# A second cross attention on TensorE written out for all batches, with its first context fetched and split earlier

### Which function is being tuned?

```python
y_dca, y_main = y[:, -DCA:, :], y[:, :-DCA, :]
kv_dca = (y_dca @ Wkv_dca + bkv_dca).reshape(b, DCA, 2, H, HD)
k_dca, v_dca = _ln(kv_dca[:, :, 0], kn_dca_w, kn_dca_b), kv_dca[:, :, 1]
q = _ln((x @ Wq + bq).reshape(b, s1, H, HD), qn_w, qn_b)
kv = jnp.concatenate([y_main @ Wk + bk, y_main @ Wv + bv], axis=-1).reshape(b, s2, H, 2 * HD)
k, v = _ln(kv[..., :HD], kn_w, kn_b), kv[..., HD:]
ctx = _attn(q, k, v)                  # 16 heads of 16, softmax over 1484 rows
ctx = ctx + _attn(q, k_dca, v_dca)    # the same over 16 rows
return ctx @ Wo + bo
```

### Which lines change?

It writes out all slots of cross_attention(1) on TensorE (the other engines keep their loops); it issues the first context's transfers before the store of x, and splits its first part during the last pair of extra rows; it takes the waits for the last addition to x, for its store and for the memsets from the entry of the stage to the instructions that need them; and it has the second of the last two row tiles written to bank 5 instead of the second half of bank 0.

```diff
@@ -74,7 +74,7 @@
 S_BANKS = ((3, 4), (6, 7))
 PAIRS = H // 2
 ROWS_AT, MIX_AT = (0, 1, 3, 5), (2, 4, 6, 7)
-DCA_ROWS = ((2, 0), (0, D))
+DCA_ROWS, DCA_LAST_ROWS = ((2, 0), (0, D)), ((2, 0), (5, 0))
 EARLY = {14: 0, 18: 1, 21: 2}
 DIFF = (4 * S, W * 2)
 HV = HD + 1
@@ -97,6 +97,11 @@
 
 def wait(eng, step, index):
     eng.wait_ge(step.sem, step.done(index))
+
+
+def dca_rows_at(g, j):
+
+    return (DCA_ROWS if j < NT - G else DCA_LAST_ROWS)[g]
 
 
 def pair(i):
@@ -496,9 +501,9 @@
                         if rows and X == 0:
                             next_rows(b - 1, c)
 
-                for c in range(CT // CHUNK):
-                    part(0, c)
                 if X == 0:
+                    for c in range(CT // CHUNK):
+                        part(0, c)
                     for c in range(CT // CHUNK):
                         part_rows(0, c)
                 parts(0, False)
@@ -538,6 +543,12 @@
             sp.wait_ge(act_whi, 4)
             sp.wait_ge(dve_wlo, 2)
             sp.dma_start(wop_x1[3], a["wop_x1"][:, 3]).then_inc(sp_wop, 16)
+            sp.wait_ge(pe_vd, 8)
+            for c in range(CT // CHUNK):
+                wait(sp, act_chi, (B - 1) * (CT // CHUNK) + c)
+                wait(sp, dve_clo, (B - 1) * (CT // CHUNK) + c)
+                span = slice(c * CHUNK * CR, (c + 1) * CHUNK * CR)
+                sp.dma_start(cxT[:, span], a["ctxT"][0, :, span]).then_inc(sp_cxT[c].sem, 16)
             wait(sp, dve_x, 5 * NT - 1)
             sp.dma_start(x_out, x[0:R, :, :].rearrange("p j d -> p (j d)")).then_inc(sp_xs, 16)
             context(1)
@@ -764,6 +775,9 @@
                 n_rows = rows_in(1, t)
                 wait(pe, act_k1T, b * CT + t)
                 wait(pe, act_t, b * CT + t - 1)
+                if at_first(b) and t == 0:
+                    wait(pe, dve_q1m, NT - 1)
+                    wait(pe, dve_x, 5 * NT - 1)
                 for m in range(2):
                     ins = pe.matmul(PS[0:n_rows, 2 + m, 0:W], keyT[:, t % 3, m, 0:n_rows], Qall[:, b, m, :],
                                     start=True, stop=True)
@@ -776,6 +790,9 @@
                 n_rows = rows_in(1, t)
                 if t == 0:
                     wait(pe, act_un, B + b - 1)
+                if at_first(b) and t == 0:
+                    pe.wait_ge(pool_init, 19)
+                    pe.matmul(PS[:, 4, 0:QW], ident[:, :], un, start=True, stop=True)
                 wait(pe, act_v, b * CT + t)
                 wait(pe, act_p, K)
                 for r in range(4):
@@ -891,9 +908,13 @@
 
                 for u in range(GROUP * CT):
                     slot(0, u)
-                with loop(pe, 1, B // GROUP) as i:
-                    for u in range(GROUP * CT):
-                        slot(i * GROUP, u)
+                if X == 0:
+                    with loop(pe, 1, B // GROUP) as i:
+                        for u in range(GROUP * CT):
+                            slot(i * GROUP, u)
+                else:
+                    for u in range(GROUP * CT, B * CT):
+                        slot(0, u)
                 for u in range(LAST):
                     slot(B, u)
 
@@ -1087,8 +1108,9 @@
             def dca_rows(js):
 
                 for g, j in enumerate(js):
-                    project([DCA.cT[:, g, k] for k in range(KC)], [wo_x1[:, k, :] for k in range(KC)], 2, DCA_ROWS[g][0],
-                            ready=(act_cT, 2 * NT + j), first=DCA_ROWS[g][1])
+                    bank, first = dca_rows_at(g, j)
+                    project([DCA.cT[:, g, k] for k in range(KC)], [wo_x1[:, k, :] for k in range(KC)], 2, bank,
+                            ready=(act_cT, 2 * NT + j), first=first)
 
             def dca_probabilities_T(js):
 
@@ -1135,12 +1157,8 @@
                 if after:
                     dca_queries_T(after)
             dca_rows(js)
-            wait(pe, dve_q1m, NT - 1)
             pe.wait_ge(dve_wlo, 3)
             pe.wait_ge(act_whi, 6)
-            wait(pe, dve_x, 5 * NT - 1)
-            pe.wait_ge(pool_init, 19)
-            pe.matmul(PS[:, 4, 0:QW], ident[:, :], un, start=True, stop=True)
             cross_attention(1)
             pe.wait_ge(sp_wop, 2 * 16)
             for j in range(NT):
@@ -1344,6 +1362,8 @@
             def keep_scores(b, t, k):
                 n_rows = rows_in(1, t)
                 K = B * CT + b * CT + t
+                if at_first(b) and t == 0:
+                    act.wait_ge(sp_xs, 16)
                 wait(act, pe_sx, K)
                 wait(act, pe_pv, K - RING)
                 act.copy(score_tile(1, k)[0:n_rows].rearrange("p (m w) -> p m w", m=2), PS[0:n_rows, 2:4, 0:W])\
@@ -1436,8 +1456,9 @@
                     if X == 0 and shared is not None:
                         keep_sums(shared)
                     for c in range(CT // CHUNK):
-                        if batch_at(first, u, SPLIT * c) is not None:
-                            split_context(X, batch_at(first, u, SPLIT * c), c)
+                        split = batch_at(first, u, SPLIT * c)
+                        if split is not None and not (X == 1 and c == 0 and at_first(split)):
+                            split_context(X, split, c)
                     if X == 1 and tile_at(first, u, KEY + 2):
                         keys_T(*tile_at(first, u, KEY + 2)[:2])
                     if less and (X == 1 or less[1]):
@@ -1562,6 +1583,8 @@
                 js, after = pair(i), pair(i + 1)
                 if after:
                     dca_query_squares(after)
+                else:
+                    split_context(1, 0, 0)
                 for g, j in enumerate(js):
                     wait(act, dve_z, 2 * NT + j)
                     act.activation(DCA.Z[:, g, :], DCA.Z[:, g, :], ACT.Exp, scale=HD ** -0.5).then_inc(act_e.sem, 1)
@@ -1574,9 +1597,6 @@
                 context_out(js, 2 * NT, DCA, bvcol)
                 if after:
                     dca_queries_T(after)
-            wait(act, dve_x, 5 * NT - 1)
-
-            act.wait_ge(sp_xs, 16)
             cross_attention(1)
 
             def expert_norm_T(j):
@@ -1872,8 +1892,9 @@
                     if X == 0 and summed is not None:
                         reciprocal_sums(summed)
                     for c in range(CT // CHUNK):
-                        if batch_at(first, u, SPLIT * c + 1) is not None:
-                            split_context(X, batch_at(first, u, SPLIT * c + 1), c)
+                        split = batch_at(first, u, SPLIT * c + 1)
+                        if split is not None and not (X == 1 and c == 0 and at_first(split)):
+                            split_context(X, split, c)
                     if less:
                         less_maximum(X, *less)
                     if X == 0 and value:
@@ -2139,7 +2160,8 @@
                        .then_inc(dve_q1m.sem, 1)
 
             def dca_add_rows(js):
-                add_rows(js, 4 * NT, banks=[bank for bank, _ in DCA_ROWS], first=[first for _, first in DCA_ROWS])
+                at = [dca_rows_at(g, j) for g, j in enumerate(js)]
+                add_rows(js, 4 * NT, banks=[bank for bank, _ in at], first=[first for _, first in at])
 
             for i in range(NT // G):
                 js, after, next_but_one = pair(i), pair(i + 1), pair(i + 2)
@@ -2160,6 +2182,8 @@
                 if after:
                     dca_masked_keys(after)
                     dca_normal_query(0, after[0])
+                if not after:
+                    split_context(1, 0, 0)
                 normal_context(js, 2 * NT, DCA)
                 if after:
                     dca_normal_query(1, after[1])
@@ -2412,10 +2436,10 @@
                 for g, j in enumerate(pair(i)):
                     wait(pool, dve_q1ss, j)
                     rsqrt_rows(rs1a[0:R, g, :], ss1a[0:R, g, :], R, H, pool_q1v, pool_q1r, j)
-            wait(pool, dve_x, 5 * NT - 1)
             pool.memset(squared[:, :, HD:HV], 1e-6).then_inc(pool_init, 1)
             pool.memset(un, 0.0).then_inc(pool_init, 1)
             pool.memset(v_even[:, :, :, 0:1], 1.0).then_inc(pool_init, 1)
+            wait(pool, dve_x, 5 * NT - 1)
             pool.memset(v_last[:, :, :, 0:1], 1.0).then_inc(pool_init, 1)
             for part in values_at:
                 pool.memset(part[:, :, :, 0:1], 1.0).then_inc(pool_init, 1)
```

### What does the profiler show before the change?

The page is one execution under the profiler, slowest core; times in us unless marked ns, Lnnn a source line. Parts: engine busy times, 40 slices in busy tenths (PEclk is TensorE's granted clock), DMA queues, the critical chain, the costliest instruction groups (busy, mean ns, idle before and its releaser), DMA issues.

```text
span 2639.7 us, 54179 instructions
## 1 busy us (share of the span) xinstructions
PE 2441.0 (92%) x16666; PEld 1682.5 (64%) x16666; DVE 1985.7 (75%) x2994; ACT 1657.9 (63%) x4993; POOL 1776.4 (67%) x963
## 2 busy tenths in 40 slices
PE   6898999999999999999998888699999999999798
PEld 5566767777777777777775666455555555555555
DVE  4465898888888888888888457568788787878554
ACT  3334766777666676677664213278888888888411
POOL 1044798888888888888884122398888888888200
PEclk9899999999999999999999899799999999999899
DMA  4001000000000000000001200100000000000200
GB/s 147 0 33 36 13 24 19 24 19 25 19 25 19 25 22 21 25 19 24 16 13 37 74 9 1 35 19 19 20 16 20 17 19 17 19 19 2 76 4 11
DMA packets 51930, 65.91 MB, mean 25 GB/s; under 512 B 4900, under 2 KB 48360, under 8 KB 50280
## 3 DMA queue, kind: packets, MB, share of 16 engines
q1 hardware_dynamic: 51656, 62.53, 7.7%
HBM read 58.58 MB, written 3.93 MB: 24 GB/s over the span
## 4 chain that ended last, share of the span: by engine, by line
PE 73%; DVE 13%; ACT 6%; issue 6%; DMA 1%; POOL 1%; DVEq 1%; SPq 0%; ACTq 0%; POOLq 0%
PE PS L768 10%; PE PS L697 8%; PE PS L805 8%; PE PS L699 8%; PE PS L698 8%; PE PS L581 5%; PE PS L784 3%; PE PS L830 3%; PE PS L1179 3%; PE PS L759 3%; PE PS L912 2%; DVE big L1779 2%; PE PS L750 2%; DVE ssr L1739 2%; DVE big L1751 1%
## 5 line engine op out<-in xcount | busy, mean ns | idle before, releaser
L2316 POOL TENSOR_TENSOR rkr<-ssr,nhalf 125x16 f32<-125x16 f32 x192 | 647.5, 3386 | 104.6 <-DVE ssr L1831 104.0
L2299 POOL TENSOR_TENSOR rkr<-vek,nhalf 125x16 f32<-125x16 f32 x192 | 613.3, 3194 | 17.7 <-issue 1.7
L697 PE MATMUL PS<-w_hi,c_hi 128*125 128x512 f32 x960 | 493.3, 514 | 22.1 <-ACT mdiag L1320 8.1
L1739 DVE TENSOR_REDUCE ssr<-big 125x4 f32<-125x512 f32 x448 | 295.8, 681 | 157.3 <-ACT big L1314 154.5
L699 PE MATMUL PS<-w_hi,c_lo 128*125 128x512 f32 x960 | 381.4, 397 | 0.0
L698 PE MATMUL PS<-w_lo,c_hi 128*125 128x512 f32 x960 | 381.0, 397 | 0.0
L1314 ACT ACTIVATE big<-PS 125x512 f32<-125x512 f32 x448 | 273.1, 615 | 96.1 <-DVE ssr L1739 95.0
L768 PE MATMUL PS<-big,keyT 128*125 (+3 forms) x768 | 329.3, 552 | 0.2 <-ACT big L1349 0.2
L1320 ACT ACTIVATE xT<-PS 125x128 f32<-125x128 f32 x640 | 181.2, 283 | 232.4 <-PE PS L699 231.2
L1768 DVE TENSOR_TENSOR big<-big 125x896 f32<-125x896 f32 (+1 forms) x264 | 289.5, 1096 | 16.3 <-ACT big L1349 11.5
L1377 ACT ACTIVATE big<-big 125x896 f32<-125x896 f32 (+1 forms) x288 | 275.4, 958 | 6.1 <-DVE big L1848 5.7
(11 more groups left out here) (295 smaller groups left out, 5155.5 us busy)
## 6 DMA issues: line engine op xcount, KB each, us to landing
big<-in_ctxT_dram SPq DMA_DIRECT2D x128, 187.5 KB, 2.4
big<-in_ctx_dram SPq DMA_DIRECT2D x64, 187.5 KB
big<-in_w_dram SPq DMA_DIRECT2D x1, 2560.0 KB, 9.8
big<-in_wq_x_dram SPq DMA_DIRECT2D x1, 2048.0 KB, 8.0
big<-in_wo_x_dram SPq DMA_DIRECT2D x1, 2048.0 KB, 17.1
vo_out<-vo SPq DMA_DIRECT2D x1, 2048.0 KB, 6.3
big<-in_factors_dram SPq DMA_DIRECT2D x1, 2048.0 KB, 9.1
vo<-vo_out SPq DMA_DIRECT2D x4, 448.0 KB, 3.7
```

Of the source, the lines that this page charges most:

```text
L697: pe.matmul(out, l_hi, r_hi, start=True, stop=False)
L1739: dve.tensor_reduce(ssr[0:CR, t % 2, 4 * n:4 * n + 4], sqr[0:CR, (sum(SUMS[:t]) + i) % 2, :].rearrange("p (h d) -> p h d", h=4), AX.X, ALU ...
L2299: pool.tensor_tensor(rkr[0:CR, t % 6, :], vek[0:CR, t % 2, :], nhalf[0:CR, 0:H], ALU.pow)\
L2316: pool.tensor_tensor(rkr[0:n_rows, t % 6, :], ssr[0:n_rows, t % 2, :], nhalf[0:n_rows, 0:H], ALU.pow)\
```

### How long did it take before?

| what | value |
|---|---|
| time, median of 3 runs | 2642.43 us (2640.12 to 2648.15) |
| the profiled execution's own time | 2641.56 us |
| its span, and mean granted TensorE clock | 2639.7 us, 0.973 of full speed |
| busy: PE, DVE, POOL, ACT | 2441.0 us (92%), 1985.7 (75%), 1776.4 (67%), 1657.9 (63%) |
| chain that ended last, by engine | PE 73%, DVE 13%, ACT 6%, issue 6%, DMA 1%, POOL 1% |
| 1700 to 1720 us: PE busy, granted clock | 12.13 us of 20, 0.58 |
| 1820 to 1900 us (slots written out): PE busy, matmuls | 74.74 us of 80, 889 |
| 1900 to 2300 us (mostly the loop): PE busy, matmuls | 371.76 us of 400, 4458 |
| PE in 1768 to 2450 us, idle for others | for the normalised keys of DVE (line 1838) 35.3 us in 29 waits, for ACT (line 1402) 4.6 us in 12, "issue" before line 697 3.7 us in 2 |

### Did it help?

Change in run time: -0.63%.

| | before | after |
|---|---|---|
| median of 20 runs | 2644.49 us | 2625.76 us |
| lowest and highest | 2637.63 to 2648.68 | 2615.57 to 2640.89 |
| ratio, 95% interval | | 0.9937 (0.9921 to 0.9952) |
| the profiled execution's own time, its span | 2641.56, 2639.7 us | 2640.71, 2638.9 us |

What follows compares the result with a forecast made beforehand. It took TensorE to set the pace, fed late at the entry of the second cross attention and held up by its loop's jumps: 2642.4 − 7 (entry) − 3.5 (loop) = about 2632 us, range 2625 to 2640.

Steps and rivals of the forecast that it cites:

- The entry: Start of the second cross attention: first key matmul follows the last row matmuls, 7.7 us to be had, about 7 us yielded.
- the subtraction of the first context part: On VectorE ahead of the last normal_context, on the chain: a term against the gain, priced at 0.54 us.
- The loop: TensorE's batches in the second cross attention: two jumps, 1.4 us each sure, at most 3.6 each; taken as 3 to 4 us.
- The 0.6 us that it took off each gap: TensorE's loop: issue gap of about 0.6 us shown by other batches, against 1.98 us at the jump.
- The chosen way to the other side: Written-out stage: TensorE waits for instructions every batch, 1.98 us for 12 batches, 24 us against 10, 2655 us; slower 0.08.

### Why was the prediction right, and where its sum was short?

The change makes the kernel faster for two reasons. The first context part is fetched and split before the last addition to x instead of behind it, so the second cross attention starts 5.2 us earlier. And TensorE's loop over four batches no longer jumps: the two turns that held a jump (a turn is the time from one batch's maxima on TensorE to the next) are 6.9 us shorter together, and the stretch from the first maxima of the stage to the end of the kernel is 7.1 us shorter. Together the traces show 12.3 us. The measured gain was 16.7 us in the first set of runs and 12.7 us in the second. The forecast of 10.5 us less (2632 us) lies below both; the first set's 2625.76 us is only just inside the range of 2625 to 2640, the second set's 2631.62 us is on the forecast. The 4 us between the two sets are not explained by any stretch. With the entry alone the kernel was 7.1 us faster than before and with the loop written out alone 5.6 us; these add up to the second set's gain, within intervals of some 4 to 5 us either way.

The entry, which the prediction put at 7 us, was right in mechanism and nearly in size. It took the first key matmul to follow the last row matmuls at once, 7.7 us earlier, and that less 0.54 us for the subtraction of the first context part ahead of the last normal_context. In the trace the first key matmul does follow them at once, 0.60 us ahead of the last addition to x instead of 7.68 us behind it, and the subtraction is on the chain with 0.46 us. But the last addition itself came later: the row matmuls ahead of it ran at a granted clock of 0.50 instead of 1.00 (1.2 instead of 2.4 GHz) and took 1.98 us a tile instead of 1.06, which the prediction didn't foresee. Counted from VectorE's last multiplication by the head mask, a step ahead of all that, the first maxima come 5.2 us earlier in both traces of the kernel after, and 6.6 us earlier with the entry alone. The early transfer and split are enough for all of it: with TensorE again waiting for the last addition and the memsets before its first keys, and the last row tile back in bank 0, the first maxima were also 6.6 us earlier (ScalarE's and GpSimd's moved waits stayed in that run), and that kernel was 11.4 us faster than before, not distinguishable from the whole change. So bank 5 and the keys ahead of the last addition bring nothing that a trace shows. In all five traces where the keys follow the row matmuls at once, the clock was 0.50 in the last row tile, and in the three where they wait it was 1.00; whether the new order causes this is not shown.

The loop, which the prediction put at 3 to 4 us, is the term that came out small: the two turns fell from 50.15 and 49.83 us to 46.54 and 46.55, 6.9 us, although ScalarE, VectorE and GpSimd still loop. The prediction counted 1.4 us for each of the two jumps as sure, up to 3.6 us each at most, and then let the other engines' loops keep part; they kept nothing. The 0.6 us that it took off each gap as usual is an issue gap of ScalarE in the chain; TensorE's own wait at that place in an ordinary batch is 0.38 us, so the gaps account for 1.98 + 1.72 − 2 × 0.38 = 2.9 of the 6.9 us. The remainder is TensorE at a granted clock of 0.50 for some 3 us in each of those turns. How much of that goes with the jump is not settled, since the kernel after has a turn of 48.26 us where before has 46.73. From the first to the last maxima after is 8.3 us shorter; beside the 6.9 us this holds a last turn 2.4 us shorter, which the stretch behind it gives back in part (1.3 us).

The cost of a jump differs from one to the next. With the loop put back and the new entry kept, the second jump had a gap of 2.64 us, then more than 6 us at a granted clock of 0.50, and a turn of 54.07 us. With one jump left, its turn was 2.3 us longer than an ordinary one, and the kernel took 2631.71 us where the kernel without a jump took 2631.62. The Trainium skill states in "Runtime: NRT & Kernel Launch", section "Instruction fetch mechanics", that a taken branch outside the instructions already fetched stalls until its target is there; the trace agrees in so far as the issue gaps of 1.72 to 2.64 us at the jumps are gone with the jumps.

The chosen way to the other side, TensorE waiting for instructions in every batch of a program that is written out, did not come: no issue gap is left in TensorE's waits of the stage, and the ordinary turns stayed at 46.4 to 46.6 us. The slots that before already had written out were indeed as dense as its loop, with TensorE 93% busy in both (the four windows of the loop sum to 371.84 us).

What brings the lower clock stays open in part. From 1775 to 2430 us the eight traces hold 16 falls of the granted clock to 0.50. Three lie right behind a jump, after gaps of 1.98, 2.35 and 2.64 us; the jump with a gap of 1.72 us and the one with gaps of 1.01 and 1.19 us had none right behind them. The other 13 lie right behind a wait of TensorE that comes once per batch, for VectorE's normalised keys; in the kernel after such a wait stands ahead of the first of its three falls (a line of TensorE's timeline, the wait in brackets; then windows with the busy time of PE, PEld, DVE, ACT and POOL and the granted clock):

```profile
1923.76 0.43 PE L770 MATMUL PS<-ident,big 125*128 125x125 f32 x2 [1.50 <-DVE big L1858]
```

```profile
1919.00:1923.00 4.00, 3.26 (x42) 1.79 (x40) 3.75 (x5) 3.79 (x9) 3.55 (x1) 1.00 0.01 4
1923.00:1927.00 4.00, 3.24 (x7) 1.76 (x8) 3.40 (x6) 1.49 (x3) 2.75 (x1) 0.67 0.00 0
1927.00:1931.00 4.00, 4.00 (x44) 2.33 (x44) 2.19 (x4) 3.33 (x7) 2.36 (x2) 0.91 0.03 5
```

This wait lasted 1.50 to 1.52 us in two of every four batches and 1.39 to 1.40 us in the other two; all 13 falls are behind the longer ones, but most of the longer ones had none. Nor did twelve waits of 1.3 us, added ahead of a batch's keys without any jump, bring a fall right behind them; a turn was 1.2 us longer, and no more. The falls make turns of 48.3 to 48.5 us: three in the kernel after, four batches apart, and two in before that hold no jump. With only the loop written out, and with the keys made to wait for x again, the same wait of 1.50 us brought no fall, as this line of the latter shows, whose clock stayed at 1.00:

```profile
1916.53 0.43 PE L770 MATMUL PS<-ident,big 125*128 125x125 f32 x2 [1.50 <-DVE big L1856]
```

From the first to the last maxima these two took 692.7 and 692.9 us, against 697.1 in the kernel after.

Also open is the scatter ahead of the stage. The store of x came at 1700.5 to 1701.1 us in the three kernels that still jump and at 1705.4 to 1715.3 us in the five traces without a jump. Of the 14.4 us by which after's trace was late there, 7.5 are already there at the first key matmul of the first cross attention (245.8 us against 238.3), 3.9 come from there to the last multiplication by the head mask, and 3.0 are the subtraction and the slower row matmuls of the new entry. One execution without a jump reached that first key matmul at 235.6 us, as early as those with jumps, so chance may explain it, but a loss that goes with the longer program isn't excluded: it would account for the loop written out alone measuring 5.6 us where its trace gained 12.7 us from the first to the last maxima.

### What carries over to other kernels?

Where one engine sets the pace of a software pipeline, its own loop's jump is worth writing out even if all others keep theirs; price a jump by the whole turn that holds it, against a turn without one, and not by its issue gap alone, and expect a spread (2.3 to 7.5 us for the five jumps here). At the entry of a stage, ask which of its inputs don't depend on the stage before, and have them there, transferred and converted, before the last dependent step ends. Where two executions of one kernel differ by more than the change is worth, compare stretches of the traces that begin and end at the same instruction, and choose a first mark that lies ahead of everything the change moves: here a mark behind it showed a gain of 8.2 us where 5.2 were gained.

### What did the runs show of the hardware that was not expected?

The time of one and the same kernel goes with TensorE's mean granted clock: over 20 executions after took 2640.9 us at 0.968 and 2615.6 us at 0.978, a spread larger than the change. Between its first and last batches the granted clock fell to 0.50 right behind waits of 1.50 to 1.52 us 13 times in the eight traces, behind the same line's waits of 1.39 to 1.40 us not once. And a jump of TensorE's loop over 48 slots had issue gaps of 1.72 to 2.64 us with a loop of three rounds, while the other engines' jumps in the same loop left the turns that hold them at 46.5 us.
